# A transformer of eight blocks on eight cores: three kernel phases become one planned program of ten layers

## The diff under test

The three phases become three sets of step functions (`window`, `middle`, `tail`) in one block. One text, `STEPS`, orders the steps of all ten layers; there is no barrier and no give-back of tiles inside it. SBUF is parted into named rooms, and the tiles of later layers are laid over those of earlier ones, with waits on the last reader (`S.window()`, `S.freed(b)`). Clearing and constant copies become steps of their own (`zq`, `zm`, `zk`, `ms`, `cn`, `gp`). The weights of the experts m and of the layers a and c are loaded once layer w is over. The order of the steps and their banks are new throughout. No step is a dummy: the 13 `dm` steps are gone. Arithmetic of the steps is the same.

```diff
-ARENA = 6144
+ROOMS = {"s0": 11300, "s1": 14372, "arena": 6144, "early": 6784, "a": 4400, "c": 4624}
...
-    tt.t.0@6 v.a.1.1 ct.t.0 w.a.1.1 m.a.1.1 y.t.0@7 tn.a.1 o.a.1@6 x.t.0 n.c.0@7 x.a.1 n.t.1@0
-    dm.25.2@2 sq.c.0 rs.c.0 sq.t.1 rs.t.1 xq.c.0 th.t.1 h1.c.0 sp.c.0 rp1.c.0 og.t.1 g.t.1
...
+    ow.w.0@1 oe.w.1 s1.w.1 ow.w.1@2 xw.w.0 ew.w.1 xw.w.1 s2.w.1 cen.f.0@3 fs.f.0 av.w.3 var.f.0@1 ro2.f.0 av.w.2 ro.f.0 ot.w.3@2 fz.f.0 yz.f.0 ot.w.2@1
+    cv.f.0 oe.w.3 p.f.0.1@2 oe.w.2 ow.w.3@3 xr.f.0.1 ow.w.2@1 p.f.0.0@4 xw.w.2 xw.w.3 zq.f.1 cen.f.1@1 xr.f.0.0 fs.f.1 zm.m.1 f1.f.0 var.f.1@2 cn.c zk.c
...
+    r.c.1.100 zx.l.0 n.l.0@6 kk.l.0@7 r.c.1.110 sq.l.0 xo.l.0 R.c.1.000@2 mx.c.1.1 rs.l.0 qn.l.0@0 r.c.1.010 la.l.0 dg.l.0 qe.l.0 tm.c.1.1@6 r.c.1.000
+    cm.c.1.1 tw.l.0 S.c.1.1@4 U.c.1.10@0 mx.c.1.0 F.c.1.1 rb.l.0@6 E.c.1.10 tm.c.1.0@2 U.c.1.11@4 kc.l.0 cm.c.1.0 E.c.1.11 U.c.1.01@0 U.c.1.00@2 E.c.1.01
...
+    def window(self, *tiles):
+        return self.last(*(("xw", "w", t) for t in tiles or "0123"))
+
+    def freed(self, b):
+
+        mine = (("x", "c", "0"), ("x", "c", "1")) if b else (("x", "c", "0"),)
+        return self.last(("x", "t", "0"), ("x", "t", "1"), *mine)
...
-        phases = [phase_window(nc, G, D), phase_middle(nc, G, D),
-                  phase_tail(nc, G, D)]
-
-        for phase in phases:
-            next(phase)
-        for phase in phases:
-            next(phase, None)
-
+        S = Plan(ph, STEPS)
+        first, second, third = window(nc, G, D, S), middle(nc, G, D, S), tail(nc, G, D, S)
+        stage = {**dict.fromkeys("w", first), **dict.fromkeys("fmatc", second), **dict.fromkeys("leoq", third)}
+
+        with nc.Block() as block:
+            @block.sync
+            def _(sp):
+                for count, pairs in G["loads"]:
+                    load_all(sp, count, pairs)
+                sp.wait_ge(*S.done("cp", "w"))
+                sp.wait_ge(*S.window())
+                for count, pairs in G["loads_after"]:
+                    load_all(sp, count, pairs)
+...
+            @block.tensor
+            def _(pe):
+                pe.wait_ge(zeroed.sem, 1)
+                for s in S.of("pe"):
+                    if s[0] == "dm":
+                        keep_busy(nc, G, S.take(pe, s), int(s[1]))
+                    else:
+                        stage[s[1]]["pe"](pe, s)
```

More of the change, by code:

```diff
@@ L81, in sb, with era, put, load @@
         return self.ctx.enter_context(self.nc.sbuf_tensor(f"{self.name}_{name}", shape, dt))
[L83 to L109, removed]
+    def era(self):
+        taken = Counter()
+        def put(rooms, shape, dt=F32):
+            words = (int(np.prod(shape[1:])) * (2 if dt == BF16 else 4) + 3) // 4
+            for name in rooms.split():
+                first = taken[name]
+                if first + words <= ROOMS[name]:
+                    taken[name] = first + words
+                    at = self.G[name][0:shape[0], first:first + words]
+                    at = at if dt == F32 else at.bitcast(dt)
+                    dims = "abcdef"[0:len(shape) - 1]
+                    return at.rearrange(f"p ({' '.join(dims)}) -> p {' '.join(dims)}", **{d: shape[1 + i] for i, d in enumerate(dims[1:], 1)}) if len(dims) > 1 else at
+            raise AssertionError((rooms, shape, dict(taken)))
+        return put
+    def load(self, when, name, pairs):
+        c = self.count(name)
+        self.G[when].append((c, pairs))
         return c
@@ L647, in phase_window @@
-    ph.done()
-def phase_middle(nc, G, D):
-    ph = Phase(nc, "mid", G)
-    P, sb, keep, X = G["P"], ph.sb, ph.keep, G["X"]
+    ld_x = ph.load("loads", "ld_x", [(xt[:], D["x"])])
+    ld_keys = ph.load("loads", "ld_keys", [(keys[:], D["L0x_keys"])])
+    G["loads"].append((ld_pack, [(pack, D["pack"])]))
+    ld_seg = ph.load("loads", "ld_seg", [(seg[:], D["seg"])])
+    ld_tables = ph.load("loads", "ld_tables", [(tables[:], D["L0x_tables"])])
+    ld_ups = ph.load("loads", "ld_ups", [(ups[:], D["L0x_ups"])])
@@ new lines, in window_pe @@
+    def window_pe(pe, s):
+        mm, turn = nc.tensor.matmul, nc.tensor.transpose
+        kind, n = s[0], s[2] if len(s) > 2 else "0"
+        t = int(n[0]) if n.isdigit() else 0
+        if kind == "xt":
+            pe.wait_ge(ld_ident.sem, 16)
+            pe.wait_ge(ld_x.sem, 16)
+            bank = S.take(pe, s)
+            for i in range(QT):
+                m = turn(P[:, bank, i * 128:(i + 1) * 128], xt[:, i, :], G["ident"][:])
+            m.then_inc(*S.up(s))
+        elif kind == "cx":
+            pe.wait_ge(ld_ident.sem, 16)
+            pe.wait_ge(ld_ctx.sem, 16)
+            bank = S.take(pe, s)
+            for i in range(2):
+                m = turn(P[:, bank, i * KT:(i + 1) * KT], ct[:, i, :], G["ident"][0:KT, 0:KT])
+            m.then_inc(*S.up(s))
+        elif kind == "pk":
+            pe.wait_ge(ld_keys.sem, 16)
+            pe.wait_ge(ld_pack.sem, 16)
+            bank = S.take(pe, s)
+            mm(P[:, bank, 0:64], keys[:, 0:128], keys[:, 128:192], start=True, stop=True)
+            mm(P[:, bank, 64:64 + R], G["centre"], wqd, start=True, stop=True).then_inc(*S.up(s))
+        elif kind == "tb":
+            pe.wait_ge(*S.done("kf", "w"))
+            pe.wait_ge(*S.done("cc", "w"))
+            bank, at, rows = S.take(pe, s), 128 * t, GONE if t else 128
+            for j in range(3):
+                m = mm(P[0:rows, bank, j * 96:(j + 1) * 96], ctp[:, at + 2 - j:at + 2 - j + rows], wk, start=True, stop=True)
+            m.then_inc(*S.up(s))
+        elif kind == "fl":
+            pe.wait_ge(ld_ups.sem, 16)
+            bank = S.take(pe, s)
+            for h in range(8):
+                m = mm(P[0:32, bank, h * R:(h + 1) * R], wkT[:, 8 * t + h, :], wqT[:, 8 * t + h, :], start=True, stop=True)
+            m.then_inc(*S.up(s))
+        elif kind == "nw":
+            pe.wait_ge(*S.done("kf", "w"))
+            pe.wait_ge(*S.done("xc", "w"))
+            bank = S.take(pe, s)
+            for i in range(QT):
+                m = mm(P[:, bank + i // 2, i % 2 * 256:i % 2 * 256 + 176], X[:, 0, i * 128:(i + 1) * 128], by, start=True, stop=True)
+            m.then_inc(*S.up(s))
+        elif kind == "ga":
+            pe.wait_ge(*S.done("oh", "w"))
+            pe.wait_ge(*S.done("rt", "w"))
+            bank, at = S.take(pe, s), slice(t * 128, t * 128 + 128)
+            of = tab[:].rearrange("p k j c -> p k (j c)")
+            mm(P[:, bank, 0:288], oh[:, 0, at], of[:, 0, :], start=True, stop=False)
+            mm(P[:, bank, 0:288], oh[0:GONE, 1, at], of[0:GONE, 1, :], start=False, stop=True).then_inc(*S.up(s))
+        elif kind == "gt":
+            pe.wait_ge(*S.done("rg", "w", str(t // 2)))
+            bank = S.take(pe, s)
+            for j in range(3):
+                m = turn(P[0:96, bank, j * 128:(j + 1) * 128], kg[:, t, j, :], G["ident"][:])
+            m.then_inc(*S.up(s))
+        elif kind == "G":
+            pe.wait_ge(ld_wqr.sem, 16)
+            pe.wait_ge(*S.last(("fe", "w", "0"), ("fe", "w", "1")))
+            pe.wait_ge(*S.done("kt", "w", n[0]))
+            bank, j = S.take(pe, s), int(n[1])
+            for e in range(2):
+                m = mm(P[:, bank + e, 0:8 * R], kgT[:, t, j, :], up[:, 8 * e:8 * e + 8, :].rearrange("p h r -> p (h r)"), start=True, stop=True)
+            m.then_inc(*S.up(s))
+        elif kind == "wf":
+            pe.wait_ge(ld_outs.sem, 16)
+            bank = S.take(pe, s)
+            for h in range(H):
+                m = mm(P[32 * (h % 4):32 * (h % 4) + 32, bank, (h // 4) * C:(h // 4 + 1) * C], wvT[:, h, :], woh[:, h, :], start=True, stop=True)
+            m.then_inc(*S.up(s))
+        elif kind == "ot":
+            pe.wait_ge(*S.values(n))
+            bank = S.take(pe, s)
+            for g in range(4):
+                for j in range(3):
+                    m = mm(P[:, bank, g * 128:(g + 1) * 128], pv[t][:, j, 4 * g:4 * g + 4, :].rearrange("p h c -> p (h c)"),
+                           G["ident"][:], start=j == 0, stop=j == 2)
+            m.then_inc(*S.up(s))
+        elif kind == "ow":
+            pe.wait_ge(*S.done("we", "w"))
+            pe.wait_ge(*S.done("oe", "w", n))
+            bank = S.take(pe, s)
+            for g in range(4):
+                m = mm(P[:, bank, 0:128], wo[:, g, :], on[:, g, t * 128:(t + 1) * 128], start=g == 0, stop=g == 3)
+            m.then_inc(*S.up(s))
@@ new lines, in window_act @@
+    def window_act(act, s):
+        ops = nc.scalar
+        kind, n = s[0], s[2] if len(s) > 2 else "0"
+        t = int(n[0])
+        if kind == "xc":
+            act.wait_ge(*S.done("xt", "w"))
+            ops.copy(X[:, 0, :], P[:, S.bank["xt", "w"], :]).then_inc(*S.up(s))
+        elif kind == "kf":
+            act.wait_ge(*S.done("pk", "w"))
+            bank = S.bank["pk", "w"]
+            ops.copy(wk[:, 32:96], P[:, bank, 0:64])
+            ops.mul(by[:, 128:176], P[:, bank, 64:64 + R], ROOT * 128.0 ** -0.5).then_inc(*S.up(s))
+        elif kind == "te":
```

(188 more changed lines are left out.)

3109 lines of the change are left out of this document (1422 added, 1687 removed).

## The computation

```python
x = x + _L0_xattn_ref(_layernorm(x), ctx_1024, itok, ...)  # 16 heads, rope, 3 keys looked back at: layer w
x = x + _L0_ffn_ref(_layernorm(x), ...)   # ln, causal conv, 16-head causal attention (f); routed experts, top 1 of 4 (m)
x = x + _L1_xattn_ref(_layernorm(x), ctx_1024, ctx_1024, ...)    # 16 heads of 8, 154 keys: layer a
x = x + _L1_ffn_ref(_layernorm(x), ...)   # soft tree of depth 8: leaf probabilities @ leaf_values (t)
x = x + _L2_xattn_ref(_layernorm(x), ctx_1024, ctx_1024, ...)    # 16 heads with biases: layer c
x = x + _L2_ffn_ref(_layernorm(x), ...)   # rmsnorm, latent causal attention (l); rmsnorm, 1 shared + top 2 of 8 experts (e)
x = x + _L3_xattn_ref(_layernorm(x), ctx_1024, ctx_1024, ...)    # softmax over the heads: layer o
x = x + _L3_ffn_ref(_layernorm(x), ...)   # rows and weights rounded to int8, matmul, scales (q)
```

## Baseline

| | before |
|---|---|
| time, median of 2 runs | 412.07 us (411.95 to 412.19) |
| the profiled execution's own time | 410.87 us |
| its span, slowest core | 409.0 us |
| PE busy, matmuls | 343.3 us (84%), 3229 |
| of these, dummy matmuls | 177 |
| DVE, ACT, POOL busy | 263.4, 168.5, 92.3 us |
| mean granted clock of TensorE | 0.933 |
| fetched from HBM | 13.56 MB |

### Its profile

The page is one execution under the profiler, slowest core; times in us unless marked ns, Lnnn a source line. Parts: engine busy times, 40 slices in busy tenths (PEclk is TensorE's granted clock), DMA queues, the critical chain, the costliest instruction groups (busy, mean ns, idle before and its releaser), DMA issues. The chain is left out here.

```text
span 409.0 us, 8394 instructions; the slowest of 8 cores (403.3 to 409.1 us)
## 1 busy us (share of the span) xinstructions
PE 343.3 (84%) x3229; PEld 224.8 (55%) x3229; DVE 263.4 (64%) x682; ACT 168.5 (41%) x343; POOL 92.3 (23%) x187
## 2 busy tenths in 40 slices
PE   4896968889999899998789888849977998974856
PEld 4553658645545488885444444346565666552442
DVE  2467983777995426456675877353883567888654
ACT  2301111386838512041733556224599774142100
POOL 1000000730435301102122112193610012016620
PEclk9968896988999999999999999988999999989858
DMA  7999000100000000001740000000000000000000
GB/s 174 194 291 284 30 2 0 34 0 2 2 2 2 2 2 0 0 0 40 152 139 2 0 2 2 2 1 1 2 0 2 2 2 2 0 2 3 2 2 14
DMA packets 13999, 14.23 MB, mean 35 GB/s; under 512 B 6619, under 2 KB 11336, under 8 KB 13640
## 3 DMA queue, kind: packets, MB, share of 16 engines
q1 hardware_dynamic: 13584, 13.51, 13.0%
q10 hardware_dynamic: 376, 0.18, 0.2%
HBM read 13.56 MB, written 0.13 MB: 33 GB/s over the span
## 5 line engine op out<-in xcount | busy, mean ns | idle before, releaser
L143 PE MATMUL P<-identb 128*128 128x512 bf16 x177 | 42.9, 396 | 0.0
L928 PE MATMUL P<-mid_buf,arena 128*128 128x256 f32 x128 | 28.6, 380 | 1.3 <-DVE mid_ot L1332 1.3
L143 PEld LDWEIGHTS P<-identb 128*128 128x128 bf16 x177 | 17.6, 102 | 21.8 <-issue 4.6
L928 PEld LDWEIGHTS P<-mid_buf,arena 128*128 128x128 f32 x128 | 24.1, 190 | 5.0 <-DVE mid_ot L1332 1.5
L2003 DVE CUSTOM_DVE_ANT_0 P<-P,arena 128x256 f32<-128x256 f32 (+1 forms) x32 | 17.1, 586 | 14.4 <-PE P L1685 14.4
L1327 DVE TENSOR_REDUCE mid_nm<-P 128x4 f32<-128x616 f32 x32 | 23.7, 786 | 1.6 <-PE P L983 1.4
L1235 DVE TENSOR_REDUCE mid_nm<-P 128x2 f32<-128x768 f32 (+3 forms) x22 | 23.3, 1110 | 1.5 <-PE P L848 1.5
L472 PE MATMUL P<-L0x_up,L0x_kgT 96*128 96x384 f32 x48 | 22.8, 633 | 1.2 <-ACT L0x_kgT L533 1.2
L1090 ACT ACTIVATE mid_buf<-P 128x1024 f32<-128x1024 f32 x20 | 19.1, 1027 | 5.6 <-PE P L864 3.6
L1685 PE MATMUL P<-tail_ks,tail_qs 128*128 128x256 bf16 (+1 forms) x96 | 17.8, 326 | 2.7 <-ACT tail_qs L1856 2.7
L1867 ACT ACTIVATE tail_work<-P,tail_nm 128x256 f32<-128x256 f32 (+1 forms) x32 | 16.9, 589 | 3.1 <-DVE tail_nm L2003 2.6
(11 more groups left out here) (521 smaller groups left out, 805.8 us busy)
## 6 DMA issues: line engine op xcount, KB each, us to landing
arena<-in_L0m_w SPq DMA_DIRECT2D x1, 2048.0 KB, 11.5
arena<-in_L0m_w SPq DMA_DIRECT2D x1, 1024.0 KB, 14.1
L0x_outs<-in_L0x_outs SPq DMA_DIRECT2D x1, 640.0 KB, 12.7
tail_w<-in_L2m_w SPq DMA_DIRECT2D x1, 640.0 KB, 4.9
mid_vf<-in_L0f_va SPq DMA_DIRECT2D x1, 512.0 KB, 8.5
L0x_tables<-in_L0x_tables SPq DMA_DIRECT2D x1, 384.0 KB, 8.0
L0x_ups<-in_L0x_ups SPq DMA_DIRECT2D x1, 320.0 KB, 9.3
mid_maxsel<-in_maxsel SPq DMA_DIRECT2D x1, 320.0 KB, 2.9
```

The source lines that it names most:

```text
L143: nc.tensor.matmul(G["P"][:, bank, :].rearrange("p (n c) -> p n c", n=4), G["identb"][:], G["identb"][:].unsqueeze(1).to_broadcast([128, 4 ...
L928: m = mm(P[:, bank, HALF * half:HALF * half + HALF], w1[:, e, half * 512 + h * 128:half * 512 + h * 128 + 128], hm[b][:, e], start=e == 0, ...
```

## A guess before measuring

No single engine was taken to bound the phases, and draining and refilling to bound the two seams. Sum: 412 - 7 - 12 - 8 - 2 + 8 = 391 us, between 375 and 407.

## On the chip

Run time went up by 3.0%.

The changed kernel takes 425.07 us (median of 11 runs, 423.23 to 428.12), the kernel before 412.61 us beside it. Its time is 1.0299 times that of before (95% interval 1.0266 to 1.0333): 3% slower, where 5% faster was forecast. Executions in which the cores of a die were disturbed are left out of this ratio.

What follows compares the result with a forecast made beforehand.

Steps and rivals of the forecast that it cites:

- the clearing and weight products move into the window stage: First seam, 66 to 73 us: part of the new order that, with f's early start, was to take 7 us off.
- The first seam: 66 to 73 us, window phase to layer f: stream 0 of f starts once two of four token tiles are through, 7 us off.
- The second seam: Tail's start from 266 us: waiting for GpSimd's constants goes, 12 us; head of l laid over stream 1 of c, 8 us.
- a loss of 8 us from the clock: Sparse stretches without dummies: clock falls to 0.50, overlap fills some of them, 8 us added.
- a gain of 2 us: Inside the layers: dummies taken away, mostly from TensorE's waiting time, and the new order together take 2 us off.
- mostly in layers e, o and q: Where the 8 us clock loss was placed, as these layers stay a serial chain.
- The rival of 424 us: 275 to 325 us: clock stays at 0.50, matmul time less dummies doubles, 33 us more than 391; chance of slower 0.12.
- 31 of about 0.4 us: Dummies padding the head of layer l up to 299 us; the rival subtracted 12 us of dummies from 45.4 us of matmuls.

## Afterwards

### Why the prediction was wrong

The main cause of the slower kernel is one step at the head of TensorE's order. The new order begins TensorE's work with a product of weights that only layer o needs, and its load is the last of the first list. TensorE stood 25.8 us for it and began at 25.9 us, where the kernel before began at 4.0. With this step alone moved into layer a, the kernel took 405.83 us in place of 425.07 (19.2 us); with the step left in place and its four loads issued first, 407.52 us (17.6 us). A second step of the kind sits in GpSimd's order: the scaling of layer e's router weights waited 14.3 us for the last late load, with the scaling of layer l's weights, for which TensorE waited, behind it. With that step moved too, 400.20 us (another 5.6 us). With both out of the way, the change is 2.8% faster than the kernel before (ratio 0.9718, 0.9692 to 0.9743). The Trainium skill says in Perfetto Trace Analysis, section Tensor Engine Instruction (MATMUL, LD_WEIGHTS), that ScalarE, VectorE and GpSimd take their instructions strictly in order and that TensorE can only pull weight loads ahead of matmuls; the trace agrees: no work of TensorE or GpSimd passed the waiting step in 25.8 and in 14.3 us.

The step of the prediction that failed: "the clearing and weight products move into the window stage", taken as work that fits into idle time. The sum has no term for what these products wait for: it was put at nothing, without a reason. The runs showed 19.2 us for the one at TensorE's head and 5.6 us for the one in GpSimd's order. The order of the steps and the list of loads both stood in the code, and the product's own wait for its four loads too; put side by side they show before any run that TensorE cannot begin until the whole first list has landed. An order planned from durations of instructions holds only where the data are there, and here the first list took 25.8 us to land and the late one 21 us (206.0 to 227.1).

Point by point (the layers run in the order w, f, m, a, t, c, l, e, o, q; a stage lasts from VectorE's last addition into the residual in one layer to that in the next, on the slowest core of a profiled execution):

- The first seam, between w and f, 7 us forecast for starting f while w still runs. The stage of f is 73.9 us before and 68.6 after, 5.3 us less. But w itself takes 3.2 us longer even with both steps moved (76.6 against 73.4), so 2.1 us are left of it: right in mechanism, three times too large.
- The second seam, between c and l, 12 and 8 us forecast for the drained engines and for the thin start of l. From the end of t to the end of l it is 109.2 us before and 92.9 after, 16.3 us less, and the tail's waiting for GpSimd's constants is gone. Against it stands that the products of layer l's weights now lie in layer a: 4.5 us of matmuls at full clock in the run with both steps moved, where the stage of a and t is still 9.1 us longer than before (52.0 against 42.9). Of the 12 us booked as gone (266.6 to 278.9 us on the chain of the kernel before), 7.1 were this work, the scaling of l's weights on GpSimd and the products with them on TensorE (start, length):

```profile
271.81 2.22 POOL arena L1520
274.03 0.95 POOL arena L1521
275.03 1.28 PE P L1599 x2
276.30 2.56 PE P L1602 x4
```

  It was moved and not removed, and the sum booked only the relief. How the rest of the 9.1 us is made up was not tried. The dummies' absence is not enough for it: taking them out of the kernel before made this stage 2.8 us longer, but with both steps moved it took 52.7 us with 136 dummies put back as well.
- Dummies (matmuls whose result no step reads) and clock, a loss of 8 us from the clock and a gain of 2 us (dummies gone, new order inside the layers) forecast, so 6 us of loss. Taking the dummies out of the kernel before alone costs 6.4 us (418.96 against 412.53), and putting 136 of them back into the changed one gives 6.4 us (418.68 against 425.07); with the two blocking steps out of the way they give 3.1 us. The net size was near for either kernel as it stood. The place was wrong: of "mostly in layers e, o and q" only e holds (2.9 us longer without dummies in the kernel before, 2.2 us shorter with them in the changed one). Behind e the kernel before takes 44.6 us with dummies and 44.3 without, the changed one 41.5 and 42.8. There VectorE is busy 20.92 of 25 us in the changed kernel while TensorE has 9.84 at 0.50, so a faster TensorE has little to give. In the changed kernel most came off in a and t (57.8 to 51.8 us) and in c and l (92.9 to 90.4).
- The rival of 424 us came near the time for another reason: its mechanism, a clock of 0.50 through 275 to 325 us, did not happen; the changed kernel had 1.00 there. That its time came near is luck. Its sum misread the dummies too: 31 of about 0.4 us were taken for 12 us, but 396 ns is the mean length of matmuls that overlap, and together the 31 kept TensorE busy for 7.0 us (177 of them for 42.9).

Of the 34.1 us between the forecast of 391 and the 425.07 measured, the two blocking steps are 24.8 (19.2 and 5.6). The rest is in the terms. With both steps moved the profiled span is 398.0 us against 409.1 before, 11.1 less where the forecast had 21. By stages: w and f together gave 2.1 us where 7 were booked, c and l 16.5 where 20 were booked, and all the others together are 7.5 us longer (a and t 9.1, e 1.5; m and what lies behind e 3.1 shorter) where 6 were booked for dummies and clock. Of the 3.2 us that w is longer, 1.7 are a later first matmul (5.7 us against 4.0). The rest of them, and what is left of the 9.1 us in a and t beside l's weights, no run took apart: their cause stays open.

### What to carry to other kernels

When steps are moved ahead in an order that an engine takes strictly one after another, look for each at the place of its load in the list of loads: one product of under 1 us held TensorE for 25.8 us here, and nothing in a plan of durations shows it. A wait for a late load belongs behind everything that does not need it; the first matmul's time and the longest waits for a DMA are the two rows to read first after a reordering. Work that leaves a seam has to be booked where it goes to: 7.1 of the 12 us taken off the second seam were work that now lies in layer a. Dummy matmuls are to be judged stage by stage, in the kernel that they are for: in the kernel before they gave 2 to 3 us each in a and t, c and l, and e, and nothing behind e, where VectorE set the pace; in the changed kernel they gave 6.0, 2.5, 2.2 and 1.3 us there and cost 2.5 in f.

### What the hardware showed

The clock depends on more than the stream of instructions. In the profiled execution of the changed kernel with both steps moved and 136 dummies put back (span 397.9 us), core 3 went from the end of t to the end of c's stream 0 in 16.5 us at a clock of 1.00, core 1 in 19.0 us at 0.86, both with the same instructions and the same 25 dummies ahead. With both steps moved and no dummies (span 398.0 us), too, one core had 16.6 us at 1.00 and another 18.8 at 0.86. So part of what dummies are worth is luck of the execution, and spans of the cores differed by 11.8 us within one profiled execution (392.6 to 404.4 us with the first step alone moved, where the kernel before has 403.3 to 409.1).

Dummies on a tile of zeros raise the clock as well: with 136 of them put back into the changed kernel the clock behind 400 us was 0.96, in place of 0.50. The Trainium skill puts it so in TensorE: Matmul & The Clock Gate, part 1, What's actually happening: "the default state is throttled, and activity releases the throttle". The trace agrees in that matmuls whose result nobody reads released it here; of the default it shows nothing, as the changed kernel's row for its first 25 us, without a matmul, has 1.00.
